# One run of scores per block on TensorE, behind the first value tile, in place of four runs

### What is the reference?

```
h = frames(x) @ D.T                                  # (256, 32, 512)
x = layernorm(layernorm(h)) * g + b
q_s, k_s, v_s = x @ wq + bq, x @ wk + bk, x @ wv + bv    # 8 heads of 64
q_p, k_p = x @ wqp + bqp, x @ wkp + bkp                  # 8 heads, 4 points of 3
logits = q_s k_s^T / 8 - |q_p - k_p|^2 * pscale[head]
h = h + softmax(logits) v_s @ wo + bo
h = h + layernorm(h) @ W[bin of layernorm(h)[..., 0]]
```

### What does the change do?

The three runs of `scores` between the feature products are taken out, and all four stand in a row behind value tile 0, where the fourth stood. Waits, counts and matmuls inside `scores` stay as they are.

```diff
@@ -1254,15 +1254,14 @@
                         if nxt and n in (7, 8):
                             pe.wait_ge(h_ready, (i + 1) * T + n - 6)
                             dct(i + 1, n - 5)
-                        if n in (5, 7, 9):
-                            scores(i, (n - 5) // 2, first)
                         n += 1
                 if nxt:
                     pe.wait_ge(h_ready, (i + 2) * T)
                 else:
                     pe.wait_ge(slot_b_d, i)
                 values(i, 0)
-                scores(i, PAIRS - 1, first)
+                for m in range(PAIRS):
+                    scores(i, m, first)
                 values(i, 1)
                 values(i, 2)
                 values(i, 3)
```

### What does the profiler show before the change?

One profiled execution on the slowest core, in us unless ns is written; L12 is line 12 of the kernel. 1 busy time (PEld: TensorE's weight loads), 2 busy tenths in 40 slices (PEclk: granted clock), 3 DMA queues, 4 the chain that ended last, 5 costly groups with the idle time before them and its releaser, 6 DMA issues. The chain is left out here.

```text
span 1434.7 us, 29879 instructions
## 1 busy us (share of the span) xinstructions
PE 1338.6 (93%) x11086; PEld 1078.5 (75%) x11087; DVE 754.2 (53%) x1600; ACT 547.4 (38%) x855; POOL 515.8 (36%) x653
## 2 busy tenths in 40 slices
PE   3789999999999999999999999999999818999997
PEld 2577778787878887787878787878787617888876
DVE  3527273645555463737372737364553646555554
ACT  2434444444444444443444444444443331111111
POOL 3324141515151514142332415151513034656654
PEclk9799999999999999999999999999999968999999
DMA  9131312213040404040303132231205144444443
GB/s 223 20 44 45 38 48 35 58 23 70 10 80 0 80 9 70 15 65 29 51 29 51 42 38 54 26 66 14 51 0 111 61 147 127 146 157 156 157 146 102
DMA packets 51821, 96.59 MB, mean 67 GB/s; under 512 B 13822, under 2 KB 14206, under 8 KB 51786
## 3 DMA queue, kind: packets, MB, share of 16 engines
q1 hardware_dynamic: 34146, 59.88, 21.2%
q0 software_dynamic: 13712, 35.82, 8.1%
q10 hardware_dynamic: 3928, 0.40, 0.3%
HBM read 49.14 MB, written 35.78 MB: 59 GB/s over the span
## 5 line engine op out<-in xcount | busy, mean ns | idle before, releaser
L1087 PE MATMUL qk_out<-z_t_high,wqk_high 128*128 128x512 f32 (+1 forms) x640 | 265.2, 414 | 6.7 <-DVE z_t_low L774 6.3
L1087 PE MATMUL qk_out<-z_t_high,wqk_low 128*128 128x512 f32 (+1 forms) x640 | 254.6, 398 | 0.0
L1087 PE MATMUL qk_out<-z_t_low,wqk_high 128*128 128x512 f32 (+1 forms) x640 | 253.9, 397 | 0.0
L1087 PE MATMUL row_out<-w_ffn_halves,z_t_high 128*128 x568 | 184.2, 406 | 4.7 <-DVE result L1044 2.6
L651 ACT ACTIVATE q_features<-qk_out,bias_scalar 64x512 f32<-64x512 f32 x128 | 87.5, 683 | 165.7 <-PE qk_out L1087 160.5
L1087 PEld LDWEIGHTS qk_out<-z_t_high,wqk_high 128*128 128x128 f32 (+1 forms) x640 | 118.2, 185 | 39.8 <-DVE z_t_low L774 8.6
L756 DVE BATCH_NORM_STATS2 stat<-h 128x6 f32<-128x512 f32 x64 | 44.4, 694 | 192.1 <-ACT h L591 192.1
L1087 PEld LDWEIGHTS qk_out<-z_t_high,wqk_low 128*128 128x128 f32 (+1 forms) x640 | 118.0, 184 | 32.4
L1087 PEld LDWEIGHTS qk_out<-z_t_low,wqk_high 128*128 128x128 f32 (+1 forms) x640 | 118.9, 186 | 26.1 <-issue 0.2
L498 POOL TENSOR_TENSOR prob<-prob,prob_scale 128x256 f32<-128x256 f32 x64 | 39.5, 617 | 242.7 <-DVE prob_scale L847 242.7
L858 DVE STREAM_TRANSPOSE prob_t<-prob 32x256 f32<-32x256 f32 x256 | 111.5, 436 | 27.7 <-POOL prob L498 24.5
(11 more groups left out here) (142 smaller groups left out, 2691.8 us busy)
## 6 DMA issues: line engine op xcount, KB each, us to landing
h_rows<-h SPq DMA_DIRECT2D x64, 257.0 KB, 2.9
samples<-in_x SPq DMA_DIRECT2D x64, 128.0 KB
w_ffn_halves<-in_L_ffn_W SPq DMA_DIRECT2D x8, 1024.0 KB, 7.5
samples<-in_x SPq DMA_DIRECT2D x64, 120.0 KB
q_features<-v SPq DMA_DIRECT2D x65, 96.0 KB
k_features<-v SPq DMA_DIRECT2D x65, 96.0 KB
gathered<-h_rows,index_now POOLq DMA_INDIRECT x71, 3.4
out<-result,index_now POOLq DMA_INDIRECT x71, 2.9
```

The source lines that it names most:

```text
L1087: last = pe.matmul(out_ap, w, m, start=n == 1, stop=n == 3 * len(pairs))
```

### How fast was the old version?

| | before |
|---|---|
| time, median of 3 | 1441.08 us |
| profiled execution | 1436.47 us (span 1434.7 us) |
| TensorE matmul, busy | 1338.6 us (93%) |
| VectorE, busy | 754.2 us (53%) |
| ScalarE, busy | 547.4 us (38%) |
| GpSimd, busy | 515.8 us (36%) |
| score matmuls | 4096, 190/197/218 ns (least/median/most), 83.6 to 1121.6 us |

### What was predicted before the run?

TensorE was taken to set the pace in a steady block, so 0.95 us less a block gives 15 us over 16 blocks, with perhaps 1 to 2 us more in block 0; forecast 1425 us, range 1419 to 1438.

### Faster or slower?

Change in run time: -0.88%.

The kernel with the change takes 1425.6 us (median of 6, 1421.73 to 1427.75); the kernel before, measured beside it, takes 1439.72 us (median of 6, 1433.92 to 1442.2). The ratio is 0.9912, with a 95% interval of 0.9897 to 0.9928, so the change makes the kernel faster by 0.7 to 1.0%. The profiled execution took 1421.73 us (span 1419.9 us), against 1436.47 us (span 1434.7 us) before.

The account below looks back on a forecast made before the run.

Parts of the forecast that it names:

- Three entries fewer save 0.95 us a block: Score runs of each block: one merged run takes about 2.6 us in place of 3.55, 15 us over 16 blocks.
- the price of one run: TensorE around a run of 64 score matmuls: 0.88 us, of which about 0.32 us is change of shape.
- Nothing should take it back: Every block: last key eviction is done over 1 us before the scores, and value tiles 1 to 3 cover the softmax.
- One wait of 2.2 us on the point rows, put into block 0: Block 0's one score wait may vanish, 1 to 2 us more if nothing else catches it.
- The softmax and the evictions hide as before: After the scores, value tiles 1 to 3 cover softmax; q and k evictions keep 2.8 us before their bank's next use.
- The way to not faster, the merged run at about 15 ns between starts: Merged run's other 192 matmuls: adds 1.2 us a block, 19 us in all, about 1445 us; same 0.13, slower 0.07.

### Why was the prediction right, and which steps of it were not?

The main cause of the outcome is the price of getting in and out of the small score matmuls, paid once in a block instead of four times. A score run of 64 matmuls has 0.57 us of starts but held TensorE for 0.88 to 0.89 us; the merged run of 256 held it for 2.80 us instead of 3.54 us. In a steady block TensorE leaves only 0.17 us open before and 0.16 us after, so the whole difference went into the time: the block fell from 67.88 to 67.11 us. Over blocks 3 to 14 that is 9.6 of the 14.8 us between the two profiles.

That it is the merging and not the new place was shown twice. TensorE's busy time in a steady block follows the number of entries, and the place hardly moves it. With four entries it is 67.67 to 67.71 us at the old place (three traces) and 67.73 and 67.75 us at the new one, where the four runs were separated by three matmuls each. With two entries, three of the runs merged at the old place, it is 67.11 us. With one entry it is 66.94 to 66.97 us (five traces). By the means of these that is 0.25 to 0.29 us for each entry saved. On one chip, merging in the loop and the last block alone brought the time from 1435.38 to 1426.78 us. The Trainium skill, "TensorEngine Tiling (Array Packing)", section "Key Properties", says that changing the tiling mode drains TensorE. By that rule a run of small tiles pays on both sides whatever its length, and the traces agree, with about 0.3 us per run of 64 beside its starts.

Step by step:

- *Three entries fewer save 0.95 us a block: too much.* The mechanism held; the saving was 0.77 us. The merged run cost 2.80 us and not 2.6 us, since it is a little less dense, 9.7 ns between starts instead of 8.9 ns. Over 16 blocks that is 12 us, not 15 us. (For the price of one run the prediction read steps of 0.20 and 0.70 us where the timeline has 0.21 and 0.69 us; the sum of 0.88 us stays.)
- *Nothing should take it back: wrong.* On the first pass through new code, in blocks 0, 1 and 2, the merged run stopped for 1.65, 2.22 and about 2.0 us. The kernel before had one such stop of 2.67 us, in block 1. Up to block 2 the change was 1.4 us behind, where the entries alone would have put it 2.3 us ahead. About 0.8 us of that is a longer stretch at half clock in block 0, ahead of the scores, which comes and goes with either order. With the merged run kept out of blocks 0 and 1 the time was 6.1 us shorter than that of the change on the same chip.
- *One wait of 2.2 us on the point rows, put into block 0: the wait was real, the block was wrong.* It belonged to the last block, at 1103 us. The order change removed it together with a half-clock stretch of 3.4 us behind it, and the last block fell from 63.9 to 59.1 us; the kernel with only that block changed showed the same 59.1 us.
- *The softmax and the evictions hide as before: right.* VectorE now idles 3.09 us before its first score maximum, 2.07 us before the change, and the last key eviction of a block ends 1.26 us before the scores start.
- *The way to not faster, the merged run at about 15 ns between starts: did not happen* in any steady block. What came instead were single stops on first passes, about 6 us in all.

The time of 1425.6 us, 0.6 us from the forecast 1425, is thus partly luck. The forecast took 16 us off 1441 us; the kernel before, measured beside the change, took 1439.7 us, and the change took 14.1 us off it. The entries gave 3 us less than forecast, and the first three blocks took back 3.7 us. The last block gave 3.9 us beyond its entries, and the end of the kernel 1.8 us. These 1.8 us are not shown to be the change's: from the mark of the last block to the end its three traces take 302.7, 302.6 and 306.1 us, the kernel before 304.5 us.

One thing stays open. On the other chips the kernel before took 1448 to 1452 us, and every kernel with another order in its steady blocks gained 17 to 26 us, more than the sum above. So the four runs apart, with no gain in the steady block, took 1433.49 us where the kernel before took 1451.53 us. Two kernels with blocks 0 and 1 in the old form, on that chip, stopped in block 1 for 5.57 and 4.04 us and took 76.9 and 75.2 us for it, against 68.3 us with the runs apart. If the kernel before does the same there, that is 7 to 9 of the 18 us, and the last block, 60.2 us in place of 63.9 us, is 4. The kernel before has no trace from those chips. Its granted clock over a whole execution is known: a median of 0.971 on that chip, 0.974 in its first trace, and 0.974 to 0.977 with the runs apart. By an estimate from these, it spent about 14 us more at half clock than the kernel with the runs apart, up to 7 us of time, a part of which is already in the two blocks. On another chip, with block 1 alone in the merged form, the time did not move clearly (ratio 0.9988, 0.9963 to 1.0012). So 5 to 7 of the 18 us are not assigned to a place.

### What carries over to other kernels?

Count how often TensorE changes between full-size and small-tile matmuls in a stage that it bounds, and read the price from the steps around one run (here 0.3 us beside 0.57 us of work); merge runs when the consumers have slack. Then look at the first pass through unrolled code: a long row of short matmuls can stop there for 2 us and more, likely because it uses up instructions faster than they arrive (argued from the packets below, not shown). With three long matmuls between the runs in blocks 0 and 1, and the merged run from block 2 on, the kernel took 1426.78 us in place of 1432.88 us. So keep long matmuls among short ones in blocks that are passed once, and merge inside the loop. A first and a last block need their own look, since waits there (2.2 us here) are not those of the steady block.

### What did the runs show of the hardware that was not expected?

- Stops of the score runs without a visible cause came only in blocks 0, 1, 2 and the last, where the packets of the instruction queue arrive: after block 2 the trace has no such packet until the last block. The stops lie behind the 183rd, 191st and 193rd matmul of the merged run of 256 in blocks 0, 1 and 2, and in the old order behind the 48th of the second run in block 1 (2.67, 4.04 and 5.57 us), and once, for 0.62 us, in block 2. Length alone does not decide: 192 matmuls in a row went through blocks 1 and 2 without a stop when they stood elsewhere, and stopped for 2.34 us in the last block.
- In all 13 stops of the merged runs, in seven traces, an instruction packet started between 0.7 us before the stop and 0.1 us after it, and TensorE went on 1.2 to 1.6 us after that packet had landed. With the runs apart the packets came in the same blocks and no score run stopped. This fits a TensorE that has run out of instructions, but no run changed their supply alone.
- A stop was often, not always, followed by a stretch at half clock: 3.4 us behind each of the three stops of about 2 us in two traces of the change, none in its first trace with stops of 1.65, 2.22 and 2.02 us, 6.8 us behind the stop of 5.57 us. So a stop of 2 us can cost 3.7 us.
- Score matmuls with 32 columns start 8.9 ns apart on average when they go to four column groups in turn. The Trainium skill, "TensorE: Matmul & The Clock Gate", section "Wait — 56ns, not 53.3ns?", gives about 25 ns as the least distance between starts however few the columns; in this case the measured 8.9 ns decides.
